# Attention, routing and experts: each chunk's way from attention to its slot records takes more quads, one record write per quad; constants cast on ScalarE, the last chunk's sums on VectorE

## The diff under test

The step numbers of a tail are set further apart: 88 steps in place of 63, successive tails start at least 55 quads apart in place of 46, and a quad carries one record write in place of two. The inverse denominators are stored ahead of the third partial load, and the normalisation is split over two steps. For the last chunk the sums, the product, the addition to x and the normalisation run on VectorE; the tile list comes after the sums of weights in VectorE's order. The bf16 casts of the identity, the mask and the triangular matrix move from VectorE to ScalarE, and TensorE waits for the tail's constants only at the first spare item that uses them. In the expert stage the gathered rows get 8 buffers in place of 4, and scatters follow ten tiles behind the gathers in place of six.

```diff
-    LAST = 62
+    LAST = 87
     tails = {s: [] for s in range(NQ + LAST + 1)}
     start = -LAST
     for j in range(NCH):
-        start = max(first[HEADS * (j + 1)], start + 46)
+        start = max(first[HEADS * (j + 1)], start + 55)
         for step in range(LAST + 1):
             tails[start + step].append((j, step))
-    SPARE = {13: "out0", 14: "out1", 17: "row0", 18: "row1", 23: "col0", 24: "col1", 26: "logit", 29: "rank"}
+    SPARE = {18: "out0", 19: "out1", 23: "row0", 24: "row1", 32: "col0", 33: "col1", 35: "logit", 38: "rank"}
 
     m_item, v_item, s_item, t_item, spare_item = {}, {}, {}, {}, {}
...
-        CONSTS = 7
+        CONSTS = 6
+
+        def sums(eng, j, step):
+
+            if step in (5, 10, 13):
+                n = (5, 10, 13).index(step)
+                eng.wait_ge(num_loaded[0], 16 * (j + 1))
+                eng.wait_ge(num_loaded[1], 16 * (3 * j + n + 1))
+                if n:
+                    eng.wait_ge(num_step, 4 * j + n)
+                eng.tensor_tensor(num, num, other, ALU.add).then_inc(num_step, 1)
+            if step == 15:
+                eng.wait_ge(inv_loaded, 32 * (j + 1))
+                eng.wait_ge(num_step, 4 * j + 3)
+                eng.tensor_tensor(num, num, inv_bc[:], ALU.mult).then_inc(num_step, 1)
+            if step == 21:
+                eng.wait_ge(score_taken, spare_item["out1", j] + 1)
+                x_c = x_t[:, :, j * CH:(j + 1) * CH]
+                eng.tensor_tensor(x_c, x_c, other, ALU.add).then_inc(x_added, 1)
+
+        def normalise(eng, j, step):
+            if step in (28, 29):
+                eng.wait_ge(newton, 5 * j + 5)
+                for i in range(2 * (step - 28), 2 * (step - 28) + 2):
+                    ins = eng.tensor_scalar(rows[:, i, :], rows[:, i, :], moments[:, i, 0:1], rstd[:, 1, i:i + 1],
+                                            ALU.subtract, ALU.mult)
+                ins.then_inc(normed, 1)
 
...
                     if step == 6:
-                        sp.wait_ge(num_step, 4 * j + 1)
-                        load_num(j, 2, 1)
-                    if step == 7:
                         sp.wait_ge(inv_ready, j + 1)
                         sp.dma_start(inv_dram[j].rearrange("(p t) -> p t", p=P), inv[:]).then_inc(inv_stored, 16)
                     if step == 8:
+                        sp.wait_ge(num_step, 4 * j + 1)
+                        load_num(j, 2, 1)
+                    if step == 9:
                         sp.wait_ge(inv_stored, 16 * (j + 1))
                         if j == 0:
                             sp.wait_ge(fill_stored, 16 * 11)
...
                         for k in range(KD):
                             sp.dma_start(inv_bc[:, k, :], by_head[k * 8:k * 8 + 8].unsqueeze(1).to_broadcast([8, DH, CH])
                                          ).then_inc(inv_loaded, 16)
+                    if step == 11:
                         sp.wait_ge(num_step, 4 * j + 2)
                         load_num(j, 3, 1)
-                    if step == 22:
-                        sp.wait_ge(normed, j + 1)
+                    if step == 30:
+                        sp.wait_ge(normed, 2 * j + 2)
                         sp.dma_start(xn_dram[j * CH:(j + 1) * CH, :].rearrange("(i p) d -> p i d", p=P), rows
...
-                    if step in (5, 7, 10):
-                        n = (5, 7, 10).index(step)
-                        pool.wait_ge(num_loaded[0], 16 * (j + 1))
-                        pool.wait_ge(num_loaded[1], 16 * (3 * j + n + 1))
-                        if n:
-                            pool.wait_ge(num_step, 4 * j + n)
-                        pool.tensor_tensor(num, num, other, ALU.add).then_inc(num_step, 1)
-                    if step == 12:
-                        pool.wait_ge(inv_loaded, 32 * (j + 1))
-                        pool.wait_ge(num_step, 4 * j + 3)
-                        pool.tensor_tensor(num, num, inv_bc[:], ALU.mult).then_inc(num_step, 1)
-                    if step == 15:
-                        pool.wait_ge(score_taken, spare_item["out1", j] + 1)
-                        x_c = x_t[:, :, j * CH:(j + 1) * CH]
-                        pool.tensor_tensor(x_c, x_c, other, ALU.add).then_inc(x_added, 1)
-                    if step == 21:
+                    if j < NCH - 1:
+                        sums(pool, j, step)
+                    if step == 28:
 
...
-                        pool.wait_ge(newton, 5 * j + 5)
-                        for i in range(4):
-                            ins = pool.tensor_scalar(rows[:, i, :], rows[:, i, :], moments[:, i, 0:1], rstd[:, 1, i:i + 1],
-                                                     ALU.subtract, ALU.mult)
-                        ins.then_inc(normed, 1)
-                    if step == 28:
+                    if j < NCH - 1:
...
-                    if step >= 47:
-                        if step == 47 and j == 0:
+                    if step >= 56:
+                        if step == 56 and j == 0:
                             pool.wait_ge(fill_stored, 16 * 11)
-                        each = -(-4 * TOPK // (LAST - 46))
-                        for n in range((step - 47) * each, min((step - 46) * each, 4 * TOPK)):
-                            i, k = divmod(n, TOPK)
-                            pool.indirect_dma_start(out=meta_dram, out_offset=bass.IndirectOffsetOnAxis(slot8[:, j % 2, i, k:k + 1], 0),
-                                                    in_=meta[:, j % 2, i, k, :], in_offset=None).then_inc(scattered[j % 2], 16)
+                        i, k = divmod(step - 56, TOPK)
+                        pool.indirect_dma_start(out=meta_dram, out_offset=bass.IndirectOffsetOnAxis(slot8[:, j % 2, i, k:k + 1], 0),
+                                                in_=meta[:, j % 2, i, k, :], in_offset=None).then_inc(scattered[j % 2], 16)
 
...
-                dve.wait_ge(const_loaded, 32)
-                dve.tensor_copy(ident_bf[:], ident[:]).then_inc(const_ready, 1)
-                dve.tensor_copy(mask_q[:, 0:P], mask).then_inc(const_ready, 1)
...
+                    if j == NCH - 1:
+                        sums(dve, j, step)
+                        normalise(dve, j, step)
...
-                dve.wait_ge(tail_loaded, 64)
-                dve.tensor_copy(earlier[:], rc[:, 0:P]).then_inc(const_ready, 1)
...
-                    if s == NQ + 32:
+                    if s == NQ + 55:
...
+                act.wait_ge(const_loaded, 32)
+                act.activation(ident_bf[:], ident[:], ACT.Copy).then_inc(const_ready, 1)
+                act.activation(mask_q[:, 0:P], mask, ACT.Copy).then_inc(const_ready, 1)
                 act.wait_ge(ones_ready, 5)
                 act.wait_ge(tail_loaded, 64)
+                act.activation(earlier[:], rc[:, 0:P], ACT.Copy).then_inc(earlier_ready, 1)
...
+                        pe.wait_ge(tail_loaded, 64)
...
+                        pe.wait_ge(earlier_ready, 1)
...
                 pe.wait_ge(wv_loaded, 32)
-                pe.wait_ge(tail_loaded, 64)
...
-    RING = 4
+    RING, ROW_RING = 4, 8
+    assert SLOT_TILES % ROW_RING == 0
     with Stage(nc, "exp") as s:
         te_row = s.sb("te_row", [1, 2 * P], I32)
         ident = s.sb("ident", [P, P])
         w_gu = s.sb("w_gu", [P, RING, KD * GU + D])
         w_dn = s.sb("w_dn", [P, RING, D])
-        rows = s.sb("rows", [P, RING, 2, D])
+        rows = s.sb("rows", [P, ROW_RING, 2, D])
...
-        def turn(pe, t, v):
-            u = v % 2
-            pe.wait_ge(rows_loaded[v], (t - v) * 8 + 32)
+        def turn(pe, t, r):
+            u = r % 2
+            pe.wait_ge(rows_loaded[r], (t - r) * 4 + 32)
             pe.wait_ge(x_ready, t + 3)
             for k in range(KD):
                 for a in range(2):
-                    mm = pe.transpose(ps_x[:, u, k, a * P:(a + 1) * P], rows[:, v, a, k * P:(k + 1) * P], ident[:])
+                    mm = pe.transpose(ps_x[:, u, k, a * P:(a + 1) * P], rows[:, r, a, k * P:(k + 1) * P], ident[:])
...
-                    pool.wait_ge(x_ready, t + 1)
+                    if t >= ROW_RING:
+                        pool.wait_ge(x_ready, t - ROW_RING + 5)
                     for a in range(2):
-                        pool.indirect_dma_start(out=rows[:, t % RING, a, :], out_offset=None, in_=xn_dram,
+                        pool.indirect_dma_start(out=rows[:, t % ROW_RING, a, :], out_offset=None, in_=xn_dram,
                                                 in_offset=bass.IndirectOffsetOnAxis(from_row[:, a, t:t + 1], 0)
-                                                ).then_inc(rows_loaded[t % RING], 16)
+                                                ).then_inc(rows_loaded[t % ROW_RING], 16)
...
-                for t in range(SLOT_TILES + 6):
+                for t in range(SLOT_TILES + 10):
                     if t < SLOT_TILES:
                         load_rows(t)
-                    if t >= 6:
-                        store_y(t - 6)
+                    if t >= 10:
```

(76 more changed lines are left out.)

## The computation

```python
# attention, on the layer-normalised x; q, k, v are projections, q and k times a rotary factor
att = jnp.einsum('bhqd,bhkd->bhqk', q, k) / scale
att = jnp.where(causal[None, None], att, -jnp.inf)
y = jnp.einsum('bhqk,bhkd->bhqd', jax.nn.softmax(att, axis=-1), v)
x = x + jnp.einsum('bte,fe->btf', y, Wo) + bo
# experts, on xn = _layernorm(x)
scores = jax.nn.softmax(xn @ gate_w.T, axis=-1)
topk_w, topk_ids = jax.lax.top_k(scores, 8)
topk_w = topk_w / (topk_w.sum(axis=-1, keepdims=True) + 1e-20)
# each token's row goes through its 8 experts: h = silu(x @ w_gate) * (x @ w_up); out = h @ w_down
x = x + (out * topk_w[..., None]).sum(axis=1)
```

## Baseline

| | before |
|---|---|
| median of 3 runs | 4919.47 us |
| profiled execution, its time | 4920.15 us |
| span of the profile | 4918.3 us |
| attention quads beside tails, 355 to 1995 us: TensorE busy | 1576.49 of 1640 us, granted clock 0.98 |
| last tail, 2000 to 2130 us: TensorE / VectorE / GpSimd busy | 15.18 / 20.09 / 61.02 us, granted clock 0.53 |
| expert stage, 2130 to 3140 us: TensorE / GpSimd busy | 941.48 / 760.77 of 1010 us |
| indirect transfers of the expert stage on GpSimd | 384 gathers of 979 ns, 384 scatters of 1010 ns, each with about 0.3 us of issue ahead |
| VectorE, bias addition of 128x1024 f32 / tensor_tensor of 128x256 f32 | 1.23 us / 0.42 us |

### One profiled run, no edit

The page is one execution under the profiler, slowest core; times in us unless marked ns, Lnnn a source line. Parts: engine busy times, 40 slices in busy tenths (PEclk is TensorE's granted clock), DMA queues, the critical chain, the costliest instruction groups (busy, mean ns, idle before and its releaser), DMA issues. The chain is left out here.

```text
span 4918.3 us, 57964 instructions
## 1 busy us (share of the span) xinstructions
PE 4056.0 (82%) x18593; PEld 1999.2 (41%) x18600; DVE 3029.9 (62%) x3369; ACT 2290.5 (47%) x4500; POOL 2434.3 (49%) x2791
## 2 busy tenths in 40 slices
PE   8688999999999999359999999655567777776789
PEld 2333333333333333148777777422223333332333
DVE  5567777878788688113223232166389999999422
ACT  4466667777777677213333333222344444443111
POOL 2446435424141240267777777745177777776100
PEclk9899999999999999679999999877789999998789
DMA  6433312121221221146666666533111111111000
GB/s 202 140 84 77 81 55 76 46 76 43 68 53 38 76 46 34 32 124 211 203 210 206 207 202 172 158 120 123 52 39 43 41 43 41 43 41 43 8 26 21
DMA packets 214986, 443.28 MB, mean 90 GB/s; under 512 B 48489, under 2 KB 105727, under 8 KB 208532
## 3 DMA queue, kind: packets, MB, share of 16 engines
q1 hardware_dynamic: 164948, 322.27, 22.2%
q0 software_dynamic: 49824, 118.36, 7.7%
HBM read 344.22 MB, written 112.99 MB: 93 GB/s over the span
## 5 line engine op out<-in xcount | busy, mean ns | idle before, releaser
L756 DVE TENSOR_REDUCE attn_part_max<-attn_score_q 128x2 f32<-128x1024 f32 (+1 forms) x1152 | 1298.8, 1162 | 370.5 <-PE attn_score_q L994 248.8
L897 ACT ACTIVATE attn_prob<-attn_score 128x512 f32<-128x512 f32 (+3 forms) x2304 | 1159.8, 565 | 421.5 <-PE attn_score L1032 418.2
L1032 PE MATMUL attn_score<-attn_q_rows,attn_k_rows 99*128 99x512 bf16 (+3 forms) x2304 | 750.2, 367 | 4.4 <-ACT attn_prob L897 4.4
L1927 POOL TENSOR_TENSOR mb_gain<-mb_dtx,mb_b_row 128x2048 f32<-128x2048 f32 x128 | 579.0, 4525 | 269.2 <-DVE mb_h L1973 238.1
L1973 DVE TENSOR_TENSOR_SCAN mb_h<-mb_decay,mb_last,mb_gain 128x512 f32<-128x512 f32 x512 | 617.5, 1265 | 70.5 <-POOL mb_gain L1927 28.5
L1050 PE MATMUL attn_acc<-attn_prob,attn_v_all 128*32 128x512 f32 (+3 forms) x4608 | 629.3, 573 | 25.7 <-issue 15.7
L994 PE MATMUL attn_score_q<-attn_k_rows,attn_q_rows 96*128 96x512 bf16 x1792 | 538.2, 381 | 11.8 <-DVE attn_v_all L747 6.0
L1857 ACT ACTIVATE mb_decay<-mb_dt,mb_a_col 128x512 f32<-128x512 f32 x512 | 350.2, 686 | 417.9 <-DVE mb_h L1973 415.3
L1785 PE MATMUL mb_ps_y<-mb_ch,mb_ident 128*128 128x512 f32 x1024 | 535.2, 673 | 1.9 <-DVE mb_ch L1981 1.9
L1032 PEld LDWEIGHTS attn_score<-attn_q_rows,attn_k_rows 99*128 99x128 bf16 x2304 | 217.1, 97 | 655.3 <-ACT attn_prob L897 410.1
L1259 POOL DMA_INDIRECT y_rows<-exp_y,exp_to_row x384 | 387.9, 1010 | 119.5 <-issue 114.2
(11 more groups left out here) (256 smaller groups left out, 5563.1 us busy)
## 6 DMA issues: line engine op xcount, KB each, us to landing
exp_w_gu<-in_gate_up SPq DMA_DIRECT2D x192, 512.0 KB
csin_got<-y_rows POOLq DMA_DIRECT2D x32, 1024.0 KB
mb_b_row<-b_rows SPq DMA_DIRECT2D x128, 256.0 KB
num_rows<-attn_acc_sb SPq DMA_DIRECT2D x128, 128.0 KB
attn_half<-num_rows SPq DMA_DIRECT2D x32, 512.0 KB, 4.5
qk_rows<-qkv_part SPq DMA_DIRECT2D x32, 384.0 KB
attn_q_rows<-qk_rows SPq DMA_DIRECT2D x128, 96.0 KB
attn_k_rows<-qk_rows SPq DMA_DIRECT2D x16, 768.0 KB
```

The lines of the kernel that those rows point to most:

```text
L756: dve.tensor_reduce(part_max[:, p % PART_RING, 2 * a:2 * a + 2, q:q + 1], score_q[:, item % 2, :, 0:width], AX_X, ALU.max).then_inc(max_ta ...
L897: act.activation(prob[:, s % 2, r, lo:CH], score[:, item % 3, lo:CH], ACT.Exp, scale=DH ** -0.5).then_inc(score_taken, 1)
L1032: pe.matmul(score[:, item % 3, lo:CH], k_rows[0:ROWS + 3, k0:k0 + P], q_rows[0:ROWS + 3, p % Q_RING, lo:CH], start=True, stop=True).then_i ...
L1927: pool.tensor_tensor(gain[:, g % 2], dtx[:, c % 2], b_row[:, g % RING, :].unsqueeze(1).to_broadcast([P, KI, CH]), ALU.mult).then_inc(gain_ ...
```

## On the chip

Run time went down by 1.7%.

The changed kernel takes 4830.38 us (median of 4 runs, 4828.17 to 4844.67) against 4916.69 us for the kernel before in runs beside it (4910.39 to 4920.1): a ratio of 0.9831, 95% interval 0.9813 to 0.985. It is faster by 86 us, where 57.5 us were forecast and 4838 us was the lower end of the range.

| stretch, by the instructions that bound it | before | after | won |
|---|---|---|---|
| to the first copy of an attention accumulator | 188.7 | 178.7 | 10.0 |
| from there to the last copy: the quads | 1811.8 | 1744.2 | 67.6 |
| to the last record write: the last tail | 125.3 | 105.7 | 19.6 |
| to the first gather of the expert stage | 21.0 | 20.5 | 0.4 |
| to the last scatter | 1000.1 | 998.8 | 1.3 |

The account below looks back on a forecast made before the run. TensorE was taken to pace attention, GpSimd the expert stage, with the last tail serial. Gains of 30 (attention) + 7 (start) + 16.5 (last tail) + 4 (expert stage) = 57.5 us gave 4862 us, range 4838 to 4886.

Parts of the forecast that it names:

- That TensorE bounds this stretch: Attention, 355 to 1995 us: TensorE sets the pace, busy 1,576 of 1,640 us at a mean granted clock of 0.98.
- How much of the gaps would go: Attention, 355 to 1995 us: wider spacing removes about a third of 63 us idle and about 30 us lost clock.
- the share of a third: Attention: one record write per quad and later spare items should remove about a third of idle and lost clock, 30 us.
- collisions of the longer tails: Attention: tails that last 87 steps leave some collisions, so not all gaps go; no size given.
- The feared slower end (4935 us): Overlapping tails: new in-order waits on GpSimd or VectorE stall TensorE and drop its clock, about 4935 us; slower 0.03.
- the waits of the products of probabilities and v that have no named releaser: Attention: PV products wait up to 4 us where GpSimd's masking stands behind two record writes per quad.
- The start: Kernel start: with casts on ScalarE, TensorE starts near 151 us, when VectorE's memset ends, instead of 159.4; 7 us.
- The last tail: Last tail, all serial: five sums and products on VectorE save 5.5 us, normalisation 3, tile list 8; together 16.5 us with rounding.
- The expert stage: Expert stage: GpSimd's 768 indirect transfers at about 1.3 us set it; eight row buffers give 4 us at fill and drain.

## Review

### Why the prediction was right in direction and too small

**The main cause.** The 86 us (4916.7 to 4830.4) come mostly from the stretch in which attention quads (four score tiles each) run beside the previous chunk's way to its records (its "tail"): it fell from 1811.8 to 1744.2 us, 67.6 us. TensorE sets the pace there, and its work is the same; 45.4 us less went to idling and 22.2 us less to a lowered clock. What made it idle was GpSimd, which does a chunk's masking and the parts of the maxima, which TensorE needs at once, in one fixed order with record writes, with sums that wait for their loads, and with a normalisation of 4.84 us. Three changes each take away a part, shown by undoing them one at a time in the changed kernel:

| undone in the changed kernel | kernel | quads |
|---|---|---|
| nothing | 4830.4 us | 1744.2 us |
| one record write per quad, two again | 4866.2 us | 1779.9 us (+35.7) |
| the partial sums, their loads, the store of the inverses, the projection and the addition to x at their old steps | 4870.2 us | 1780.0 us (+35.8) |
| room around the normalisation | 4849.8 us | 1760.6 us (+16.4) |

The kernels' medians rise by 35.8, 39.8 and 19.4 us, so the prices don't hang on the one profiled execution of each. The three prices add up to 87.9 us, more than the 67.6 us won in all, and the single write added by itself to the kernel before won only 6.9 us of quads (4909.8 us in all). So the parts don't add. The likely reason, argued and not tested, is that all of it is one engine's order: with the single write alone the gap of 7.86 us at the projection shrank to 5.31, but a gap of 2.82 us elsewhere grew to 5.13, behind a sum that waited for its load.

**That TensorE bounds this stretch, and that its gaps and its clock are what can be won: right.** It was forecast from its busy share and a clock of 0.98, and both terms moved.

**How much of the gaps would go: wrong, and this is the step that failed.** The forecast put idle time at 63 us and lost clock at 30 us and took a third of the two, 30 us; the stretch gave 67.6. Two things were off. The smaller: it was read from 355 us on; from the first accumulator copy, at 188.7 us, TensorE idled 82.3 us, not 63. The larger: the share of a third, for which no working was given. The 82.3 us of idle time and the 22.2 us of clock make 104.5 us, and two thirds of that came back. The one reason given for holding the rest back, collisions of the longer tails, weighed little: of the gaps of over 1 us, 51.6 us in 18 pieces before, four are left, 7.5 us in all. The feared slower end (4935 us), new in-order waits where longer tails overlap, did not show either.

The forecast also named too few causes. It laid the waits of the products of probabilities and v that have no named releaser, 15.7 us, to masking behind record writes. Three of them, 10.2 us, do stand there; those at 281 and 1033 us (2.37 and 2.82 us) end with a masking behind a sum, with no record write near. Of the 18 gaps, nine (28.5 us) stand beside record writes and nine (23.1 us) do not. The longest of the latter, 7.07 us at 1659 us, ends with parts of the maxima behind a sum that waited 15.7 us for its load, since SyncE would not ask for that load before it had seen the store of the inverses land. The change asks for that store earlier, ahead of the third of the four partial loads, and the forecast gave this no price.

**The clock.** In the quads before, the granted clock was 0.5 (1.2 in place of 2.4 GHz) for 64.9 us, in eleven pieces; after, for 3.4 us in one. Each of the eleven falls came in a gap of TensorE or at most 1.4 us behind its end: in the gap from 450.2 to 458.1 us the clock fell at 454.5, it rose again at 461.3, and the four matmuls of the projection behind the gap took 3.55 us, the next three of the same shape 1.55 us. The Trainium skill, "TensorE: Matmul & The Clock Gate", section "HAM oscillation — how this bites in real kernels", describes the same chain, that a wait for data lets the gate close and the next matmuls start cold. The trace agrees: with the gaps gone, the clock gave 22.2 us on top of the 45.4 us of idle time.

**The start: right, and a little more.** It was forecast that TensorE would start near 151 us once ScalarE casts the constants, for 7 us. It started at 150.96 us, 8.4 us earlier. The casts moved alone brought the first accumulator copy from 188.7 to 179.6 us. Beside GpSimd's memset of 10.33 us two casts of 128x128 took 8 us on VectorE and 0.31 and 0.29 us on ScalarE; VectorE's third cast of this size, which started as the memset ended, took 0.85 us. The Trainium skill, "GPSIMD Engine Reference", section "1. Specifications", says that GpSimd shares its SBUF interfaces with VectorE and names some kinds of VectorE instruction that contend; the durations agree with that, but no run here shows in which mode the cast runs.

**The last tail: right, 19.6 us for 16.5.** Forecast were 5.5 us for five additions and products on VectorE, 3 for the normalisation and 8 for the tile list, which no longer stands ahead of the comparisons that fill the slot records. The tile list gave 7.9 us. From the last copy to the output projection 4.8 us went, and from the projection to the normalised rows 6.9 us. That part holds the addition to x (2.34 to 1.22 us), the normalisation (4.84 to 1.38 us, forecast 1.7), and 2.2 us that were not in the sum: the projection itself became shorter (6.60 to 5.26 us), as the clock rose 3.2 us into it in place of 5.9, and the transposes of x behind it took 1.06 us in place of 1.94, as they still ran at full clock. These 2.2 us are luck: no change was made for them. The Trainium skill, "GPSIMD Engine Reference", in its opening paragraphs, calls VectorE roughly twice as fast as GpSimd for elementwise work; the product agrees (1.23 against 2.34 us), the normalisation went further (3.5 times).

**The expert stage: the bound right, the gain wrong.** It was forecast that GpSimd's 768 indirect transfers back to back set it and that eight row buffers in place of four give 4 us at its fill and drain. From the first gather to the last scatter it took 1000.1 us before, 998.8 after, and 999.4 in the changed kernel with the old four buffers. The 4 us were 1.3, and 2.2 us were lost behind the last scatter, until the next stage's first memset (8.8 us with four buffers, 10.95 with eight). The change would be as fast without this part (4826.55 us, one run).

**What stays open.** From the last scatter to the end the changed kernel is 8.2 us slower in its profile, which the forecast did not have. Of this 2.2 us are the stage boundary just named. 3.3 us are in the scans of the Mamba stage, which the change doesn't touch (998.7 us from the first to the last before, 1002.0 after). They come with the moved casts: the kernel before with only the casts moved has 1002.0 too, all six kernels with moved casts have 1001.9 to 1002.1, and the two without them (the one before, and it with one record write per quad) 998.7. Why casts in the attention stage should lengthen these scans is not known. The rest is spread over the stages around them.

### What to carry to other kernels

Where one engine works in a fixed order for a pacing engine and also for a background chain, count its time per slot of the pacing loop. Here two record writes took 2.5 of 3.0 us; one per slot, and loads asked for two slots ahead of the sum that waits on them, with no wait for a store in between, kept it on time. Sort the pacing engine's gaps by the work that stands beside each: here half of them had no record write near, and a change to the writes alone could not close them. Undo the parts of such a change from the finished kernel as well as trying them on the old one: one part alone won 7 us of quads at the old end and cost 36 us when it was taken out at the new end. When sizing the gain, take the pacing engine's whole idle time over the whole stretch plus its lost clock, and justify what is expected to stay, not what is expected to go.

### What the hardware showed that was not expected

- The scatters of the expert stage, now ten tiles behind the gathers, make ScalarE wait for their landing for 636.0 us in all, and this costs nothing, since GpSimd's issue of transfers is the bound either way: with scatters six tiles behind, ScalarE has no such wait, and the stage takes 999.4 us in place of 998.8. The group of ScalarE in the changed kernel's page:

```profile
L1228 ACT ACTIVATE exp_y<-exp_ps_y,exp_weight 128x256 f32<-128x256 f32 x384 | 160.9, 470 | 654.6 <-DMA y_rows<-exp_y,exp_to_row 636.0
```

- A small store took long to be seen. Before, SyncE waited up to 11.2 us for the store of 32 KB of inverse denominators before it could ask for the last partial sum. That longest one was issued at 1642.88 us, right behind loads of 512, 96 and 768 KB, and landed 11.6 us later; the median of the eight was 4.8 us. That the loads ahead of it are the cause is not shown. SyncE's waits for it in the kernel before, between 176 and 2000 us, and in the changed kernel between 176 and 1925 us, where the store comes ahead of the third load:

```profile
SPq L548 <- DMA inv_rows<-attn_inv: 38.4, 7, 11.2
```

```profile
SPq L575 <- DMA inv_rows<-attn_inv: 4.2, 2, 3.8
```
